# Two more warm matmuls ahead of a decoder layer's first product, six between its chunks, and later loads held behind a weight

## The chip, the cores and the metric

The kernel runs on the 8 cores of one Trainium2 chip. Every core works on one sequence of the batch, with the same program and its own data. The metric is the device time of one execution in microseconds (us): that of the slowest core.

## The reference

A decoder layer in float32, for a batch of 8 sequences with 512 tokens and 256 features: linear attention with a low-rank key and value path, cross attention over 512 context rows, and a feed-forward stage with four low-rank experts. Each is followed by a residual sum and a layer norm. The change lies in the very first products, the low-rank projection and the query projection of the linear attention:

```
q  = (x @ Wq + bq).reshape(b, t, H, DH)
kv = ((x @ Wd + bd) @ Wu + bu).reshape(b, t, H, 2 * DH)
k, v = (kv[..., :DH], kv[..., DH:])
q, k = elu(q) + 1, elu(k) + 1
context = einsum('bthd,bthe->bhde', k, v)
out = einsum('bthd,bhde->bthe', q, context) * z      # z: one over q . sum of k
x = layernorm(x + out.reshape(b, t, D) @ Wo + bo)
... cross attention and feed-forward, each with a residual sum and a layer norm
```

## The kernel before, in words

Each engine has an instruction list of its own, written by hand in the order in which it runs; semaphores tie the lists together. Matrices have their features on the 128 partitions, so the 256 features are C = 2 chunks. `xT` is the sequence, transposed; `w_dq` holds `Wd` (64 columns) and `Wq` (256 columns) side by side, and both come in two chunks, each with a semaphore of its own (`xT_in[c]`, `w_dq_in[c]`).

**Loads.** ScalarE issues the two chunks of `w_dq` and then `cols` (the biases) on its queue (L584, L585). SyncE issues all other loads on its queue, one after the other, with no wait between them (`load`, L361): `xT` in two chunks, `w_u`, `ctxT`, `w_k2`, `rows`, `x`, `w_v2`, `w_o`, `w_q2`, `loraB`, `w_o2`, `w_ga`. The trace calls `w_k2`, `w_v2` and `w_q2` `w_k`, `w_v` and `w_q`. After them SyncE waits for ScalarE's first part of the keys and issues copies inside the chip.

**TensorE.** It waits until VectorE has filled the tile `warm` and then multiplies that tile with itself seven times (`keep_warm`, L1048; the results land in PSUM bank 7 and are read by nobody). Then comes `project_half` (L1033) for each of the two chunks: each waits for its chunk of `w_dq` and of `xT`, and the two accumulate the low-rank product in bank 0. Behind them, in this order: the first half of the query projection (L1027), the up-projection with `w_u` (L1062), the second half of the query projection (L1027), the context products (L1071), which want the keys and values from ScalarE and VectorE, the products with the block-diagonal context (L1081), ahead of which TensorE also waits for `ctxT` and `w_k2`, the first key products of the cross attention (L1033 again), transposes (L1091), and the output projection (L1041), which wants `w_o`. A float32 product of 128x512 is two matmul rows in the trace, so "x2" in a row of L1033 is one product.

**GpSimd.** It builds constants first; the last and longest is a memset of `KS` (L455). Then it waits for `x` and `rows`, adds a bias row to `x` (L459), splits `loraB` (L477 to L480), and then waits for ScalarE's second part of the keys (L484). VectorE adds the attention's result to that `x` (L803).

Of the kernel before, what the change touches and what calls it, by code (L numbers as in the profile page):

```python
# [69 lines left out]
def decoder_layer(nc, d):  # L70
# [4 lines left out]
    NT, C, FC = T // P, D // P, F // P  # L75
# [23 lines left out]
    with ExitStack() as ctx:  # L99
# [3 lines left out]
        def sem(name):  # L103
            return ctx.enter_context(nc.semaphore(name))
# [111 lines left out]
        w_dq_in = [sem(f"w_dq_in{c}") for c in range(C)]  # L216
# [141 lines left out]
        @block.sync  # L358
        def _(sp):
            def load(dst, src, signal):  # L360
                sp.dma_start(dst, src).then_inc(signal, 16)  # L361

            def by_chunk(name):
                return d[name].rearrange("(c p) n -> p c n", p=P)

            for c in range(C):
                load(xT[:, c, :], xT_v[:, c, :], xT_in[c])
            load(w_u[:, :], d["attn_Wu"], w_u_in)
            load(ctxT[:, :, :], c_v, ctxT_in)
            load(w_k2[:, :, :], by_chunk("xattn_WkT"), w_k2_in)  # L370
            load(rows[:, :], d["rows"].partition_broadcast(P), rows_in)
            load(x[:, :, :], x_v, x_in)
            load(w_v2[:, :, :], by_chunk("xattn_WvT"), w_v2_in)
            load(w_o[:, :, :], by_chunk("attn_Wo"), w_o_in)
            load(w_q2[:, :, :], by_chunk("xattn_WqT"), w_q2_in)
            load(loraB[:, :], d["ffn_BT"], loraB_in)
            load(w_o2[:, :, :], by_chunk("xattn_WoT"), w_o2_in)
            load(w_ga[:, :, :], by_chunk("ffn_WgA"), w_ga_in)


            def stack_K(c, part, a):
                for t in range(NTERM):
                    if K_PART[t] == part:
                        sp.dma_start(KS[t * DH:(t + 1) * DH, a * HL + c:(a + 1) * HL:C, :],
                                     k_part[part][a * P // 2:(a + 1) * P // 2, c, :]).then_inc(KS_in[C * c + a], 16)

            def stack_Q(c, part, signal, count):
                sp.wait_ge(signal, count)
                for t in range(NTERM):
                    for a in range(1 - c, 2):  # L390
                        if Q_PART[t] == part:
                            sp.dma_start(QS[t * DH:(t + 1) * DH, a * HL + c:(a + 1) * HL:C, :],
                                         q_part[part][a * P // 2:(a + 1) * P // 2, c, :]).then_inc(QS_in[c], 16)

            for c in range(C):
                sp.wait_ge(khi_ready, c + 1)
                stack_K(c, 0, 0)
                sp.wait_ge(kmid_ready, c + 1)
                stack_K(c, 1, 0)
                sp.wait_ge(klo_ready, c + 1)  # L400
                stack_K(c, 2, 0)
                if c == 0:
                    for part in range(NSPLIT):
                        stack_K(c, part, 1)
            stack_Q(0, 0, qhi_ready, 2)
            stack_Q(0, 1, qmid_ready, 2)
            stack_Q(0, 2, qlo_ready, 2)
            for part in range(NSPLIT):
                stack_K(1, part, 1)
            stack_Q(1, 0, qhi_ready, 3)  # L410
            stack_Q(1, 1, qmid_pool, 1)
            stack_Q(1, 2, qlo_pool, 1)

            sp.wait_ge(setup_pool, SETUP_LORA)
            for t, w in enumerate(K_PART):
                sp.dma_start(lora_k[t * DH:(t + 1) * DH, :], loraB_part[w][:, :]).then_inc(lora_in, 16)

            sp.wait_ge(QS_in[1], 16 * 2 * NTERM)
            sp.wait_ge(mx_free, NT * (GH - 1) + 1)
            sp.wait_ge(V_done, KT)  # L420
            load(w_i[:, :].rearrange("p (c n) -> p c n", c=C), by_chunk("ffn_WiT"), w_i_in)
            load(w_out[:, :].rearrange("p (c n) -> p c n", c=FC), by_chunk("ffn_WoT"), w_out_in)

            for h in range(2):
                sp.wait_ge((fin_act, fin_dve)[h], NT // 2)
                sp.dma_start(out_v[:, 2 * h:2 * h + 2, :], fin[:, 2 * h:2 * h + 2, :]).then_inc(out_st, 16)
            sp.wait_ge(out_st, 16 * 2)
# [595 lines left out]
        def _(pe):  # L1023
# [7 lines left out]
            def project_half(bank, w, src, cols, c, done, rows=P):  # L1031

                ins = nc.tensor.matmul(ps[0:rows, bank, :], w[:, c, cols], src[:, c, :], start=(c == 0), stop=(c == C - 1))  # L1033
                if c == C - 1:
                    ins.then_inc(done, 1)
# [9 lines left out]
            def keep_warm(bank, n):  # L1045

                for _ in range(n):
                    nc.tensor.matmul(ps[:, bank, :], warm[:, 0:P], warm[:, :], start=True, stop=True)  # L1048


            pe.wait_ge(warm_ready, 1)
            keep_warm(7, 7)
            for c in range(C):
                pe.wait_ge(w_dq_in[c], 16)
                pe.wait_ge(xT_in[c], 16)
                project_half(0, w_d, xT, slice(0, RL), c, lat_done, RL)
# [436 lines left out]
```

## Time and profile before

| | |
|---|---|
| time, median of 3 runs | 148.62 us (147.57 to 148.75) |
| the profiled execution | 147.25 us |
| its span on the slowest core (core 2) | 145.3 us |
| spans of the 8 cores | 143.0 to 145.3 us |
| busy on core 2: TensorE, VectorE, ScalarE, GpSimd | 130.8, 99.3, 72.5, 64.7 us |
| chain that ended last, by engine | TensorE 71%, VectorE 14%, ScalarE 4%, DMA 4% |
| loads ahead of `ctxT`: `xT`, `w_dq`, `w_u` | 2 x 256, 2 x 160 and 130 KB |

The profile's page for core 2, in 40 slices of 3.63 us; the digits are tenths:

```profile
PE   6599999988988999999999999999979989999900
PEclk9959999999999999999999999999999999999985
DMA  4799600133223322691000000000000000000003
```

The first row is TensorE's busy share, the second the clock that it was granted (10 tenths are the full 2.4 GHz, 5 are 1.2 GHz), the third the busy share of the core's 16 DMA engines. The span is one core's time from its first to its last instruction; 147.25 - 145.3 = 1.95 us of the execution's time lie around it. Matmuls are pipelined: the duration of a row reaches into the next row.

### The profile page before, as it was taken

How to read it: one execution, taken by the hardware profiler on the slowest of the kernel's cores; microseconds unless marked ns; L12 is line 12 of the kernel's file. 1: busy time of each engine (PE TensorE's matmuls, PEld its weight loads, DVE VectorE, ACT ScalarE, POOL GpSimd, SP SyncE). 2: the span in 40 equal slices, each digit the busy share in tenths (PEclk: the TensorE clock that was granted, in tenths of full speed). 3: DMA queues.
4: the chain of work that ended last, by engine and by line, in shares of the span. 5: the costliest groups of instructions: out<-in, count | busy, mean ns of one | idle time of the engine just before them, and what ended most of it. 6: DMA issues, size and time to landing. Idle time of an engine off the chain costs nothing.

```text
span 145.3 us, 2164 instructions; the slowest of 8 cores (143.0 to 145.3 us)
## 1 busy us (share of the span) xinstructions
PE 130.8 (90%) x748; PEld 70.8 (49%) x748; DVE 99.3 (68%) x228; ACT 72.5 (50%) x105; POOL 64.7 (45%) x103
## 2 busy tenths in 40 slices
PE   6599999988988999999999999999979989999900
PEld 2034486655434564232333323324739964799900
DVE  2003766976996978779897984493561848999882
ACT  3016604174166778786868787672154016663030
POOL 6899950544734636154851600000047000999230
PEclk9959999999999999999999999999999999999985
DMA  4799600133223322691000000000000000000003
GB/s 117 206 274 283 180 0 0 51 100 108 103 99 107 106 95 56 170 373 37 0 5 0 0 0 0 0 5 0 0 0 5 2 0 0 0 0 5 0 0 144
DMA packets 8968, 9.55 MB, mean 66 GB/s; under 512 B 2237, under 2 KB 7613, under 8 KB 8958
## 3 DMA queue, kind: packets, MB, share of 16 engines
q1 hardware_dynamic: 8526, 9.09, 20.2%
q10 hardware_dynamic: 432, 0.33, 1.1%
q8 instruction: 6, 0.10, 0.3%
q14 instruction: 4, 0.03, 0.1%
HBM read 5.94 MB, written 0.52 MB: 45 GB/s over the span
## 4 chain that ended last, share of the span: by engine, by line
PE 71%; DVE 14%; ACT 4%; DMA 4%; issue 2%; POOL 2%; POOLq 1%; ACTq 0%; DVEq 0%
PE ps L1216 10%; PE ps L1177 10%; PE ps L1204 9%; PE ps L1347 8%; PE ps L1369 7%; DMA w_dq<-in_attn_Wdq 4%; PE ps L1187 3%; PE ps L1033 3%; DVE stats L732 3%; PE ps L1114 3%; PE ps L1027 2%; PE ps L1240 2%; PE ps L1359 2%; ACT QS L592 1%; PE ps L1071 1%
## 5 line engine op out<-in xcount | busy, mean ns | idle before, releaser
L820 DVE TENSOR_REDUCE nm<-ps 128x1 f32<-128x512 f32 x64 | 41.1, 687 | 7.8 <-PE ps L1177 7.8
L668 ACT ACTIVATE prob<-ps 128x1024 f32<-128x1024 f32 x32 | 32.1, 1023 | 10.9 <-PE ps L1204 10.8
L1177 PE MATMUL ps<-KS,QS 96*128 96x512 bf16 x64 | 21.5, 381 | 1.3 <-ACT QS L592 1.2
L1204 PE MATMUL ps<-QS,KS 99*128 99x512 bf16 x64 | 18.8, 380 | 0.7 <-ACT QS L592 0.7
L570 POOL TENSOR_TENSOR hid_part<-prob,hid_part 128x512 fp32r<-128x512 f32 x7 | 11.9, 1733 | 11.5 <-ACT hid_part L592 11.5
L1216 PE MATMUL ps<-prob,V 128*32 128x512 f32 x128 | 16.8, 604 | 0.0
L465 POOL TENSOR_TENSOR rstd<-vareps,half 128x2 f32<-128x2 f32 x4 | 2.8, 696 | 26.2 <-DVE vareps L738 26.1
L1177 PEld LDWEIGHTS ps<-KS,QS 96*128 96x128 bf16 x64 | 6.0, 96 | 16.7 <-DVE nm L820 10.4
L1369 PE MATMUL ps<-w_out_part,hid_part 128*128 128x256 f32 x96 | 12.5, 289 | 0.0
L1347 PE MATMUL ps<-x2T_part,w_i_part 128*128 128x256 f32 (+1 forms) x72 | 12.5, 327 | 0.0
L1369 PEld LDWEIGHTS ps<-w_out_part,hid_part 128*128 128x128 f32 x96 | 12.0, 189 | 0.3
L592 ACT ACTIVATE QS<-ps 3x1024 bf16<-3x1024 bf16 (+1 forms) x11 | 9.5, 862 | 4.5 <-PE ps L1141 2.2
L1048 PE MATMUL ps<-warm 128*128 128x512 bf16 x32 | 9.9, 434 | 1.2 <-DVE warm L725 1.2
L1347 PEld LDWEIGHTS ps<-x2T_part,w_i_part 128*128 128x128 f32 x72 | 10.2, 190 | 1.2 <-issue 0.2
L754 DVE SCALAR_TENSOR_TENSOR qT<-qexp,qT 128x512 f32<-128x512 f32 x2 | 1.6, 808 | 11.3 <-ACT qexp L597 11.3
L1204 PEld LDWEIGHTS ps<-QS,KS 99*128 99x128 bf16 x64 | 5.5, 98 | 7.2 <-issue 3.0
L999 DVE TENSOR_TENSOR prob<-prob,O 128x512 f32<-128x512 f32 x8 | 7.8, 971 | 0.3
L455 POOL MEMSET KS<- 3x8192 bf16 x1 | 6.9, 6920 | 0.1
L592 ACT ACTIVATE hid_part<-prob 128x512 fp32r<-128x512 f32 x7 | 4.4, 633 | 4.9 <-PE ps L1369 3.1
L523 POOL CAST nm_part<-nm 128x8 bf16<-128x8 f32 x6 | 1.2, 192 | 12.2 <-DVE nm L820 12.2
L592 ACT ACTIVATE attT<-ps 128x512 f32<-128x512 f32 (+1 forms) x6 | 2.9, 490 | 7.1 <-PE ps L1091 5.3
L1048 PEld LDWEIGHTS ps<-warm 128*128 128x128 bf16 x32 | 3.3, 107 | 5.5 <-issue 1.9
(192 smaller groups left out, 217.7 us busy)
## 6 DMA issues: line engine op xcount, KB each, us to landing
KS<-k_part SPq DMA_DIRECT2D x24, 64.0 KB, 2.6
QS<-q_part SPq DMA_DIRECT2D x18, 64.0 KB, 2.6
w_i<-in_ffn_WiT SPq DMA_DIRECT2D x1, 1024.0 KB, 6.4
w_out<-in_ffn_WoT SPq DMA_DIRECT2D x1, 1024.0 KB, 8.9
xT<-in_xT SPq DMA_DIRECT2D x2, 256.0 KB, 4.7
ctxT<-in_ctxT SPq DMA_DIRECT2D x1, 512.0 KB, 8.0
x<-in_x SPq DMA_DIRECT2D x1, 512.0 KB, 11.4
out<-x SPq DMA_DIRECT2D x2, 256.0 KB, 2.1
```

Of the source, the lines that this page charges most:

```text
L455: step(nc.gpsimd.memset(KS[ROWS:MROWS, :, :], 1.0))
L570: nc.gpsimd.tensor_tensor(hid_part[1][:, f % HID, :], hid[:, f, :], hid_part[0][:, f % HID, :].bitcast(F32), ALU.subtract).then_inc(hid_lo, 1)
L592: return nc.scalar.activation(dst, src, ACT.Copy)
L668: nc.scalar.activation(prob[:, u % PROBS, 2 * i:2 * i + 2, :], ps[:, SC[p % 2]:SC[p % 2] + 2, :], ACT.Exp, scale=SCALE).then_inc(exp_done, 1)
L820: nc.vector.reduce_max(nm[:, g % 2, t, j:j + 1], ps[:, RING_BANK["max", n], :], AX_X, negate=True)\
L999: nc.vector.tensor_tensor(hid[:, f, :], hid[:, f, :], t2[:, f % 2, :], ALU.add).then_inc(h_ready, 1)
L1048: nc.tensor.matmul(ps[:, bank, :], warm[:, 0:P], warm[:, :], start=True, stop=True)
L1177: nc.tensor.matmul(ps[:, bank, :], QS[0:ROWS, slot(g, j), chunk(t)], KS[0:ROWS, slot(g, j), :], start=True, stop=True).then_inc(mx_done, 1)
L1204: last = nc.tensor.matmul(ps[:, SC[p % 2] + a, :], KS[0:MROWS, head, chunk(kt)], QS[0:MROWS, head, :], start=True, stop=True)
L1216: last = nc.tensor.matmul(ps[32 * j:32 * j + 32, VALUE_BANK[g], :], V[:, kt, GH * g + j, :], prob[:, u % PROBS, j, :], start=(kt == 0), st ...
L1347: nc.tensor.matmul(ps[:, f % Z, ts], w_i_part[w][:, c * F + f * P:c * F + (f + 1) * P], x2T_part[a][:, c, ts], start=(n == 0 and c == 0 an ...
L1369: last = nc.tensor.matmul(ps[:, Z + j // 2, (j % 2) * D:(j % 2 + 1) * D], hid_part[a][:, f % HID, chunk(j)], w_out_part[w][:, f * D:(f + 1 ...
```

## The change

It has three parts. Ahead of the first product TensorE does nine warm matmuls, not seven. Between the two chunks of that product it does six more. And SyncE waits, behind the load of `w_u` and ahead of that of `ctxT`, until the second chunk of `w_dq` has landed; all loads behind that one are issued after it.

```
@@ SyncE @@
             for c in range(C):
                 load(xT[:, c, :], xT_v[:, c, :], xT_in[c])
             load(w_u[:, :], d["attn_Wu"], w_u_in)
+            sp.wait_ge(w_dq_in[C - 1], 16)
             load(ctxT[:, :, :], c_v, ctxT_in)
             load(w_k2[:, :, :], by_chunk("xattn_WkT"), w_k2_in)
             load(rows[:, :], d["rows"].partition_broadcast(P), rows_in)
@@ TensorE @@
             pe.wait_ge(warm_ready, 1)
-            keep_warm(7, 7)
+            keep_warm(7, 9)
             for c in range(C):
+                if c:
+                    keep_warm(7, 6)
                 pe.wait_ge(w_dq_in[c], 16)
                 pe.wait_ge(xT_in[c], 16)
                 project_half(0, w_d, xT, slice(0, RL), c, lat_done, RL)
```

On TensorE the start of the list read like this before, with what each row waits for (`warm` is the tile of the warm matmuls; here a product is one row):

```order
L1048 MATMUL ps<-warm 128x512 [waits warm_ready]
L1048 MATMUL ps<-warm 128x512 x6
L1033 MATMUL ps<-xT,w_dq 64x512 [waits xT_in0,w_dq_in0]
L1033 MATMUL ps<-xT,w_dq 64x512 [waits xT_in1,w_dq_in1]
L1027 MATMUL ps<-xT,w_dq 128x512 x2
L1062 MATMUL ps<-w_u,lat 128x512 [waits setup_dve,lat_ready,w_u_in]
```

and reads like this now (line numbers are one to three higher):

```order
L1049 MATMUL ps<-warm 128x512 [waits warm_ready]
L1049 MATMUL ps<-warm 128x512 x8
L1034 MATMUL ps<-xT,w_dq 64x512 [waits xT_in0,w_dq_in0]
L1049 MATMUL ps<-warm 128x512 x6
L1034 MATMUL ps<-xT,w_dq 64x512 [waits xT_in1,w_dq_in1]
L1028 MATMUL ps<-xT,w_dq 128x512 x2
L1065 MATMUL ps<-w_u,lat 128x512 [waits setup_dve,lat_ready,w_u_in]
```

The six stand between the two products and wait for nothing; the second product's wait comes after them. On SyncE, where each row is a load, the list now reads:

```order
L361 DMA xT<-in_xT 128x512 x2
L361 DMA w_u<-in_attn_Wu 65x512
L361 DMA ctxT<-in_ctxT 128x2x512 [waits w_dq_in1]
L361 DMA w_k<-in_xattn_WkT 128x2x256
L361 DMA rows<-in_rows 128x784
L361 DMA x<-in_x 128x1024
```

The order is that of before; the wait on `ctxT`'s row is new, and it holds everything behind it on this queue.

## Rows read from the trace of the kernel before

**Rows 1.** Spans and clocks of the cores, three of the eight:
```profile
core 0: 143.5 us, clock 0.992
core 2: 145.3 us, clock 0.973
...
core 7: 144.9 us, clock 0.992
```

**Rows 2.** Chain of waits of core 2: start us, us, what:
```profile
1.24 5.98 DMA w_dq<-in_attn_Wdq
```

**Rows 3.** Timeline, core 2, TensorE: start us, us, line, names, shapes, count [idle before]:
```profile
1.25 3.16 PE L1048 MATMUL ps<-warm 128*128 128x512 bf16 x7 [1.25 <-DVE warm L725]
4.64 1.07 PE L1033 MATMUL ps<-xT,w_dq 128*64 128x512 f32 x2 [0.23 <-DMA w_dq<-in_attn_Wdq]
7.26 1.58 PE L1033 MATMUL ps<-xT,w_dq 128*64 128x512 f32 x2 [1.55 <-DMA w_dq<-in_attn_Wdq]
...
17.16 2.05 PE L1071 MATMUL ps<-kv 128*128 128x129 f32 x16
19.12 2.17 PE L1081 MATMUL ps<-ctxbd,qT 128*128 128x136 f32 x16
...
24.08 3.62 PE L1041 MATMUL ps<-w_o,attT 128*128 128x256 f32 x16
...
29.25 1.03 PE L1048 MATMUL ps<-warm 128*128 128x512 bf16 x4
```

**Rows 4.** Timeline, core 0, TensorE:
```profile
4.60 1.09 PE L1033 MATMUL ps<-xT,w_dq 128*64 128x512 f32 x2 [0.19 <-DMA w_dq<-in_attn_Wdq]
7.23 1.07 PE L1033 MATMUL ps<-xT,w_dq 128*64 128x512 f32 x2 [1.54 <-DMA w_dq<-in_attn_Wdq]
...
15.21 2.04 PE L1071 MATMUL ps<-kv 128*128 128x129 f32 x16
```

**Rows 5.** Timeline, core 7, TensorE:
```profile
5.47 1.97 PE L1033 MATMUL ps<-xT,w_dq 128*64 128x512 f32 x2 [1.05 <-DMA w_dq<-in_attn_Wdq]
7.63 1.89 PE L1033 MATMUL ps<-xT,w_dq 128*64 128x512 f32 x2 [0.20 <-DMA w_dq<-in_attn_Wdq]
9.45 1.98 PE L1027 MATMUL ps<-xT,w_dq 128*128 128x512 f32 x4
...
16.88 2.05 PE L1071 MATMUL ps<-kv 128*128 128x129 f32 x16 [0.29 <-DVE kv L749]
```

**Rows 6.** Timeline, core 6, TensorE:
```profile
4.88 1.62 PE L1033 MATMUL ps<-xT,w_dq 128*64 128x512 f32 x2 [0.46 <-DMA w_dq<-in_attn_Wdq]
```

**Rows 7.** Stretches, core 2: us, busy by engine, granted clock, DMA share, GB/s:
```profile
0.00:7.26 7.26, 4.24 (x9) 1.08 (x10) 0.82 (x3) 1.49 (x2) 5.40 (x21) 1.00 0.62 162
7.66:11.00 3.34, 3.34 (x5) 1.18 (x4) 0.00 (x0) 0.68 (x1) 3.28 (x2) 0.50 0.99 272
```

**Rows 8.** Timeline, core 2, SyncE's queue: start us, us of issuing:
```profile
2.21 0.40 SPq L361 DMA_DIRECT2D ctxT<-in_ctxT  x1
2.66 0.47 SPq L361 DMA_DIRECT2D w_k<-in_xattn_WkT  x1
...
3.67 1.80 SPq L361 DMA_DIRECT2D x<-in_x  x1
...
7.01 0.84 SPq L361 DMA_DIRECT2D w_o<-in_attn_Wo  x1
```

**Rows 9.** Transfers, core 2: count, KB each, us from issue to landing:
```profile
x<-in_x SPq DMA_DIRECT2D x1, 512.0 KB, 11.4
...
w_k<-in_xattn_WkT SPq DMA_DIRECT2D x1, 256.0 KB, 8.9
...
w_o<-in_attn_Wo SPq DMA_DIRECT2D x1, 256.0 KB, 9.5
```

**Rows 10.** Timeline, core 2, GpSimd:
```profile
15.23 3.15 POOL L459 TENSOR_TENSOR x<-x,rows 128x256 f32<-128x256 f32 x4 [0.35 <-DMA x<-in_x]
...
26.84 1.16 POOL L484 TENSOR_TENSOR k_part<-kf,k_part 128x512 bf16<-128x512 f32 x1 [6.31 <-ACT k_part L592]
```

## The prediction for the changed kernel

> **What bounds the kernel now.** I read the spans of all cores first. The time is that of the slowest core, and the eight spans reach from 143.0 to 145.3 us: core 2 is last, core 7 is 0.4 us ahead of it, core 0 stands for the quick ones at 143.5 [rows 1]. So the question is what sets core 2 apart. The chain of waits of core 2 begins with a transfer: 5.98 us of it, until 7.22 us, is the second half of `w_dq` on its way, and from there the chain runs on TensorE [rows 2].
>
> The timelines of TensorE's matmuls show where the cores part. Core 2 starts the second product (the second row of L1033) at 7.26 us and the products of L1071 at 17.16 [rows 3]; core 0 starts the same two at 7.23 and 15.21 [rows 4]. They begin together and are 1.95 us apart eight microseconds later. From L1071 on nothing is different any more: 145.3 - 17.16 = 128.1 us on core 2, 143.5 - 15.21 = 128.3 on core 0, 144.9 - 16.88 = 128.0 on core 7 [rows 1, 3 to 5]. All that tells the cores apart lies ahead of L1071.
>
> What differs there is TensorE's clock. The granted clock of core 2 is 0.50, the 1.2 GHz level, over the whole stretch from 7.66 to 11.00 us [rows 7]. Ahead of it TensorE had nothing to do for 1.55 us [rows 3]. Core 0 waited 1.54 us in the same place and kept its speed [rows 4], so the gap alone does not settle it, but it is where the clock can be lost. Core 7 shows the other way to lose time: after its seven warm matmuls it stood idle for 1.05 us until `w_dq`'s first half came, and then both products took 1.97 and 1.89 us [rows 5] where core 0 took 1.09 and 1.07 [rows 4]. That is the lower level again, by the durations; the seven warm matmuls run at it on every core (3.16 us for 7, 0.45 each, against 1.03 for 4, 0.26 each, later) [rows 3]. Core 6 lies between: idle for 0.46 us, first product 1.62 us, so its clock rose while that product ran [rows 6].
>
> **The change, part by part.** *Two more warm matmuls ahead of the first product.* They start where the seven end, at 1.25 + 3.16 = 4.41 us [rows 3]. At 0.45 us each they end at 5.31, at 0.22 (half) at 4.86; I take 5.0 to 5.3. Where `w_dq`'s first half lands at 4.6 us (core 0) the first product is 0.3 to 0.7 us later, and that costs nothing by itself: the second product waits for 7.2 us anyway. On core 7 the half lands at about 5.4, so the two delay nothing and fill most of the 1.05 us gap [rows 5].
>
> *Six warm matmuls between the products.* At full clock 6 x 0.22 to 6 x 0.26 = 1.3 to 1.55 us, I take 1.4 [rows 3]; at the lower level 6 x 0.45 = 2.7. They lie in the 1.54 us gap, but they stand in TensorE's order: the second product cannot start before they end, even if its data is there. On a core whose clock is up: 5.0 + 1.07 + 1.4 = 7.5 us, against 7.23 before, so core 0 loses 0.25 us and ends near 143.75. On core 7, with the gap now 0.1 to 0.6 us, I take the first product to behave like that of core 6 (1.62 us): 5.47 + 1.62 + 1.4 = 8.5 us, less 0.1 of overlap of neighbours, 8.4. That is 0.8 us later than its 7.63 of before, but from there at full clock: core 0 needed 15.21 - 7.23 = 7.98 us from the second product to L1071, so L1071 starts at 16.4 instead of 16.88.
>
> *The loads behind `w_dq`.* SyncE now waits for `w_dq`'s second half before it issues `ctxT`, and ten loads stand behind that wait: `ctxT`, `w_k2`, `rows`, `x`, `w_v2`, `w_o`, `w_q2`, `loraB`, `w_o2`, `w_ga`. What may be gained: by 7.26 us core 2 had moved 162 GB/s x 7.26 us = 1.18 MB [rows 7], of which `xT`, `w_dq` and `w_u` are 0.96 MB (sizes in the table above); at most 0.2 MB was moved ahead of its turn, which at 272 GB/s [rows 7] is 0.8 us. So `w_dq` lands between 0 and 0.8 us earlier. I take 0.2, and it gains nothing on the path, since the warm matmuls end no sooner than 7.2. What may be lost: nothing to 5.0 us per load, since `ctxT` was issued at 2.21 and is now issued at about 7.2 [rows 2, 8]. The upper bound is covered. `w_k2` landed at 2.66 + 8.9 = 11.6 [rows 8, 9]; 5 us later is 16.6, and L1081 on core 2 wants it at 19.12 [rows 3]. `w_o` landed at 7.01 + 9.5 = 16.5, would be 21.5, and is wanted at 24.08 [rows 3, 8, 9]. `x` landed at 3.67 + 11.4 = 15.1, would be 20.1; GpSimd's bias add takes 3.15 us from 15.23 and the work behind it goes on until 26.84 - 6.31 = 20.53, so 2.15 us more; started at 20.1 both would end at 25.4, before the 26.84 at which GpSimd has its next work [rows 8 to 10]. So the wait on SyncE is free, with 1.4 us to spare at the very worst.
>
> The Trainium skill, "DMA: Bandwidth & Descriptors", section "Rules for kernel authors", says the opposite of this edit: issue a transfer early and wait on it late. By that rule the hold gives away cover; by the trace the cover given away is some that nobody used, and the sum stays as it is.
>
> *Sum.* The slowest core is then one like core 7: L1071 at 16.4, end at 16.4 + 128.3 = 144.7 us. The profiled execution took 147.25 us with a span of 145.3, so 1.95 us lie around the span: 146.65, or 0.6 us less than this execution. The runs shown have a median of 148.62, 1.4 us above the profiled one. In the profile all that differs between cores sits in the stretch that the change works on, so I take it that what differs between executions sits there too: a core that starts its second product as late as core 7 (0.4 us after core 2) and then loses its clock like core 2 would start L1071 at 17.16 + 0.4 = 17.5 and give 147.6 us, and a longer slow stretch gives more [rows 3, 5]. With the clock held on every core that surplus goes, and the time is 146.6 us in every run.
>
> **Rivals.** *The surplus stays.* The 1.4 us between profile and median come from elsewhere (a late start, late transfers). Then only the 0.6 us are gained: 148.62 - 0.6 = 148.0. For it: no profile shown explains 148.7. Against: after L1071 the cores agree within 0.3 us. The Trainium skill, "TensorE: Matmul & The Clock Gate", section "Part 1: The HAM clock gate", has a rule that comes out here too: it puts the cost of the ramp at under 1% of a typical span, which would be under 1.45 us of these 145.3. The trace does not bear that out on core 2, where L1071 is 1.95 us (1.3%) late.
>
> *Every core is up in time.* If the nine matmuls bring the clock up before 5.4 us on all cores, core 7 does its first product in 1.07 us and starts the second at 5.47 + 1.07 + 1.4 - 0.1 = 7.85 us [rows 4, 5]: L1071 at 15.8, end 144.1, time 146.05. With both halves of `w_dq` landing earlier too, all cores start it at about 7.2 as core 0 did: end 143.5, time 145.4.
>
> *Slower.* On a late core the clock may stay low through the first product and the six matmuls, which then delay the second product instead of filling a gap: 5.47 + 1.82 + 2.7 = 10.0 us. If it goes on as core 7 did before (16.88 - 7.63 = 9.25 us to L1071), L1071 is at 19.2, the end at 147.3 and the time 149.2, 1.4% above the profiled run, and 150.6 with the surplus of the median. It decides from the point where the six end after 17.16 - 7.98 = 9.2 us on any core. For it: core 7 was slow until 9.45 although it worked from 5.47. Against: cores 0, 2 and 6, which stood idle for 0.19, 0.23 and 0.46 us ahead of the first product, did it in 1.09, 1.07 and 1.62 us, so the clock was up by its end [rows 3, 4, 6].
>
> **How the numbers follow.** Forecast 0.54, every core up 0.12, surplus stays 0.26, slower 0.08. A measurement of this kernel can tell about 1% from no change, so faster is under 147.1 us: 0.54 + 0.12 = 0.66; within 1%: 0.26; slower: 0.08. Predicted is the forecast, 146.6 us; its own range is 146.1 to 147.1. The range goes from the best case, 145.4, to a little above the surplus case, 148.3, which leaves out the slower one and the upper edge of that case.
>
> **What will show it.** Right, if no core has a granted clock of 0.50 between 5 and 15 us, if the second product takes 1.07 us on every core and starts between 7.2 and 8.5, and if the spans lie within 143.5 to 144.8. The step on the loads is right if GpSimd's bias add starts later and its later wait for ScalarE is shorter but still there, and if L1081 and L1041 wait for no transfer. Wrong, if a second product starts after 9 us, or the six matmuls take 2.7 us on the slowest core, or `x` comes so late that the add into `x` on VectorE waits for GpSimd, or if the spans shrink but the runs stay at 148.

## The result, and the profile after

| | before | after |
|---|---|---|
| time, median (range), 4 runs each | 148.56 us (147.57 to 148.75) | 146.93 us (146.44 to 146.97) |
| ratio after to before, 95% interval | | 0.9896 (0.9848 to 0.9944) |
| the profiled execution, its slowest span | 147.25, 145.3 us (core 2) | 146.92, 144.9 us (core 2) |

The changed kernel is about 1% faster in this comparison; in two later ones the ratio was 0.9927 and 1.0006 (below). The ratios leave out executions in which a whole die ran longer at a lower clock and those more than 1.5% above their kernel's shortest, so they do not weigh long executions evenly, while times in us are medians of all.

The spans and mean granted clocks of the cores after the change:

```profile
core 0: 143.8 us, clock 0.993
core 1: 144.6 us, clock 0.994
core 2: 144.9 us, clock 0.984
core 3: 143.7 us, clock 0.992
core 4: 143.5 us, clock 0.991
core 5: 144.5 us, clock 0.993
core 6: 144.5 us, clock 0.989
core 7: 143.9 us, clock 0.982
```

The last core moved only from 145.3 to 144.9 us, and the quick ones became slower (core 0 from 143.5 to 143.8) [rows 1]. The gain of the median, 1.6 us, is mostly not in the profiled pair, which differ by 147.25 - 146.92 = 0.33 us. The rest lies in the executions of before that were longer than its profile, of which no trace was taken.

The page of core 2, three rows of the 40 slices, and the first row of the chain that ended last (share of the span by engine):

```profile
PE   6999999988988999999999999999979989999910
PEclk9999999999999999999999999999999999999985
DMA  3769940133233222790000000000000000000003
```

```profile
PE 78%; DVE 12%; ACT 3%; issue 3%; POOL 2%; POOLq 1%; DVEq 0%
```

The granted clock's 5 in the third slice is gone, and so are the DMA's 4% of the chain: on this core nothing waits for `w_dq` any more. The DMA row's two 9s have moved from the third and fourth slices to the fourth and fifth: the held loads now come in one block behind `w_dq`.

TensorE's timeline of core 2 (start, duration, engine, line, operation, count, idle time before; L1049, L1034 and L1074 are the lines 1048, 1033 and 1071 of before):

```profile
1.25 4.02 PE L1049 MATMUL ps<-warm 128*128 128x512 bf16 x9 [1.25 <-DVE warm L726]
5.20 1.97 PE L1034 MATMUL ps<-xT,w_dq 128*64 128x512 f32 x2
7.10 1.47 PE L1049 MATMUL ps<-warm 128*128 128x512 bf16 x6
8.50 1.07 PE L1034 MATMUL ps<-xT,w_dq 128*64 128x512 f32 x2
...
16.47 2.04 PE L1074 MATMUL ps<-kv 128*128 128x129 f32 x16
```

And of core 0:

```profile
5.20 1.07 PE L1034 MATMUL ps<-xT,w_dq 128*64 128x512 f32 x2
6.20 1.47 PE L1049 MATMUL ps<-warm 128*128 128x512 bf16 x6
7.60 1.07 PE L1034 MATMUL ps<-xT,w_dq 128*64 128x512 f32 x2
...
15.58 2.04 PE L1074 MATMUL ps<-kv 128*128 128x129 f32 x16
```

Against [rows 3 to 5]: the gap behind the warm matmuls is closed, the second product takes 1.07 us on both (and on the six other cores), and no row waits for a transfer. The first product still shows on which core the clock rises late: 1.97 us on core 2, the 1.2 GHz level by its duration, 1.07 on core 0. The granted clock does not show this: for 5.00 to 7.20 us on core 2 it reads 1.00. Where before the data of the second product came last, now the six warm matmuls do: SyncE on core 2, which waits for the same half of `w_dq`, goes on at 6.98 us, and the product starts at 8.50.

SyncE's issue of two held loads on core 2, and GpSimd's add and its later wait there:

```profile
6.98 0.40 SPq L361 DMA_DIRECT2D ctxT<-in_ctxT  x1
...
8.45 0.43 SPq L361 DMA_DIRECT2D x<-in_x  x1
```

```profile
17.14 3.31 POOL L460 TENSOR_TENSOR x<-x,rows 128x256 f32<-128x256 f32 x4 [2.25 <-DMA x<-in_x]
...
26.58 1.16 POOL L485 TENSOR_TENSOR k_part<-kf,k_part 128x512 bf16<-128x512 f32 x1 [4.09 <-ACT k_part L593]
```

`ctxT` is issued 4.77 us later than before, but `x` is there only 1.9 us later (17.14 against 15.23), since its own way to landing fell from 11.4 to 8.6 us [rows 8 to 10]. GpSimd's later wait shrank from 6.31 to 4.09 us and is still there.

### The profile page after: what moved, and what is told of

Its sections match the earlier page's. It is cut to its first block, busy times and chain, and to the rows that moved or that the text cites. A ratio compares the mean times of both kernels' runs of the same rounds, so it can differ in the third digit from the quotient of the medians.

```text
span 144.9 us, 2180 instructions; the slowest of 8 cores (143.5 to 144.9 us)
## 1 busy us (share of the span) xinstructions
PE 132.1 (91%) x756; PEld 71.2 (49%) x756; DVE 99.3 (69%) x228; ACT 72.5 (50%) x105; POOL 64.6 (45%) x103
## 4 chain that ended last, share of the span: by engine, by line
PE 78%; DVE 12%; ACT 3%; issue 3%; POOL 2%; POOLq 1%; DVEq 0%
PE ps L1219 10%; PE ps L1180 10%; PE ps L1207 9%; PE ps L1350 8%; PE ps L1372 7%; PE ps L1049 5%; PE ps L1034 4%; PE ps L1190 3%; DVE stats L733 3%; PE ps L1117 3%; PE ps L1028 3%; PE ps L1065 2%; PE ps L1243 2%; PE ps L1362 2%; ACT QS L593 1%
## 5 line engine op out<-in xcount | busy, mean ns | idle before, releaser
L1049 PE MATMUL ps<-warm 128*128 128x512 bf16 x40 | 12.2, 436 | 1.2 <-DVE warm L726 1.2
L1049 PEld LDWEIGHTS ps<-warm 128*128 128x128 bf16 x40 | 4.1, 108 | 8.1 <-issue 4.1
```

## The experiments

Each edit is against the changed kernel. The runs were made on three chips, where the kernel before had medians of 147.49, 149.11 and 148.65 us; times are compared on one chip only. The theory of the prediction: the time is that of the core that loses its clock ahead of L1071; the warm matmuls keep the clock, and the hold on the loads is worth nothing. The rivals: the six cost what they save, or the hold is what gains.

### First chip: the parts alone

**The hold alone.** Seven warm matmuls and none between, SyncE's wait kept.

```
-            keep_warm(7, 9)
+            keep_warm(7, 7)
             for c in range(C):
-                if c:
-                    keep_warm(7, 6)
```

> Seven warm matmuls and none between the products, as before; only SyncE's wait stays. Theory W (the warm matmuls make the gain, by keeping TensorE's clock up): the gap between the products stays, at least one core runs its second product in more than 1.4 us, and the time is that of before, 147.8 to 148.9 us. Theory H (the hold makes it: w_dq lands sooner when nothing competes, so the gap closes): 146.6 to 147.3 us, and every second product takes 1.07 us.

Measured: 146.45 us, ratio 0.9888 (0.9826 to 0.9951). The slowest core was core 1 at 144.6 us; the seven others ended at 142.7 to 143.8. Core 1's first two products:

```profile
5.10 3.84 PE L1034 MATMUL ps<-xT,w_dq 128*64 128x512 f32 x4 [0.68 <-DMA w_dq<-in_attn_Wdq]
```

So the hold gains by itself, which the theory had at nothing: the time is near that of theory H, a little below its range. Yet two cores (1 and 7) still did both products at the lower level, as theory W had it. The second half of `w_dq` took 5.59 us to landing in the mean over the cores, against 5.83 before: 0.24 us sooner.

**The warm matmuls alone.** Nine and six, no wait on SyncE.

```
-            sp.wait_ge(w_dq_in[C - 1], 16)
```

> Nine and six warm matmuls, without SyncE's wait. Theory W: 146.4 to 147.0 us, as the changed kernel or up to 0.5 us less, since GpSimd's bias add starts near 15.2 us again and no longer stretches VectorE's rows on ctxbd and qT at 17 us. Theory H: 148 us or more, as before.

Measured: 146.9 us, ratio 0.9927 (0.989 to 0.9964). Every second product took 1.07 us, starting at 7.27 to 8.25. The warm matmuls do keep the clock without the hold, and gain about as much as the hold does alone. The two gains don't add up in the whole change. That can be because both remove the same loss, or because something in the pair costs; the next two runs test the second.

**Nine ahead, none between, with the wait.**

```
             for c in range(C):
-                if c:
-                    keep_warm(7, 6)
```

> The changed kernel without the six between the products: nine warm matmuls and SyncE's wait. Theory W in full (the six are needed): in the gap left before the second product, 0.3 to 1 us, at least one core loses its clock, and the time is 147.3 to 148.5 us. Theory N (the nine bring the clock up and the six only delay): second products start at 6.6 to 7.9 us, the slowest L1071 near 15.8, and the time is 145.8 to 146.4 us.

Measured: 145.62 us (145.41 to 145.74), ratio 0.9843 (0.9788 to 0.9897), the best on this chip and a little below the range of theory N. The eight spans were 142.3 to 143.3 us. Core 1, whose gap was the longest:

```profile
5.13 1.07 PE L1034 MATMUL ps<-xT,w_dq 128*64 128x512 f32 x2
7.14 1.07 PE L1034 MATMUL ps<-xT,w_dq 128*64 128x512 f32 x2 [0.94 <-DMA w_dq<-in_attn_Wdq]
```

The clock outlasts the gap that the six were to fill (0.94 us at most here), so in this execution they would only delay.

**Nine ahead, twelve between, with the wait.**

```
                 if c:
-                    keep_warm(7, 6)
+                    keep_warm(7, 12)
```

> The changed kernel with twelve warm matmuls between the products, not six. If the six stand on the path that sets the end, six more move every second product by 6 x 0.23 = 1.4 us: starts at 8.8 to 9.9 us, time 148.2 to 148.5 us. If they fill a wait for w_dq, the second products move by less than 0.5 us and the time stays under 147.4 us.

Measured: 147.97 us, ratio 1.0026 (0.9993 to 1.0059): the whole gain is gone, though the time is a little below the range expected for six on the path. Core 7:

```profile
6.65 2.76 PE L1049 MATMUL ps<-warm 128*128 128x512 bf16 x12
9.35 1.07 PE L1034 MATMUL ps<-xT,w_dq 128*64 128x512 f32 x2
```

Six more take 2.76 - 1.47 = 1.29 us, and the slowest spans are 145.8 to 146.4 us, 1.3 above those of nine and six without the wait on this chip (144.5 to 145.1). Beside the kernel with none between, from which it differs in nothing else, the twelve cost 147.97 - 145.62 = 2.35 of their 2.76 us. So the matmuls between the products lie on the path nearly one for one. Six with the wait were not run on this chip; that they cost their part follows from these two and is measured on the third chip.

### Second chip: how many ahead, and repeats

**Nine ahead alone.** Neither the six nor the wait.

```
-            sp.wait_ge(w_dq_in[C - 1], 16)
...
-                if c:
-                    keep_warm(7, 6)
```

> Nine warm matmuls alone: no six, no wait on SyncE. If the two extra matmuls carry the clock and the hold only brings the second half of w_dq 0.3 us sooner (5.6 against 5.9 us to landing in the runs so far), the time is 145.8 to 146.4 us and every second product takes 1.07 us. If the hold is needed as well, because without it the gap ahead of the second product stays long enough for some core to lose its clock, single cores end at 145 us or later and the time is 147.0 to 148.5 us.

Measured: 148.0 us, ratio 0.9884 (0.9843 to 0.9924), in the range of the second expectation. In the profile core 1 was last at 146.5 us:

```profile
5.11 1.07 PE L1033 MATMUL ps<-xT,w_dq 128*64 128x512 f32 x2
8.29 1.93 PE L1033 MATMUL ps<-xT,w_dq 128*64 128x512 f32 x2 [2.11 <-DMA w_dq<-in_attn_Wdq]
```

A gap of 2.11 us, behind a product that had run at full clock, lost it; gaps of up to 1.58 us on the seven other cores did not. This is the case at which the hold and the six aim: a late second half. What they add to the nine is not told by the times on this chip: the changed kernel took 147.42 us, but has the higher ratio (0.9927, below).

Core 4 of the same profile shows something that the theory lacked. It began L1071 at 15.12 us, among the earliest, and ended at 145.6, so 130.5 us later, not 128.1. TensorE's rows:

```profile
15.12 2.04 PE L1071 MATMUL ps<-kv 128*128 128x129 f32 x16
...
69.64 0.61 PE L1187 MATMUL ps<-identb,nm_part 128*3 128x128 bf16 x8 [2.36 <-POOL nm_part L529]
```

The 2.36 us were lost at 67 to 70 us, far behind the change, in a wait for GpSimd's `nm_part`.

**Eleven ahead, none between, with the wait.**

```
-            keep_warm(7, 9)
+            keep_warm(7, 11)
             for c in range(C):
-                if c:
-                    keep_warm(7, 6)
```

> Eleven warm matmuls ahead of the first product, none between, with SyncE's wait: the idle stretch is filled ahead of the first product, where a late first product costs nothing until 6.1 us. They end at 5.3 to 6.0 us, the first product at 6.4 to 7.4, and the second half of w_dq lands at 6.4 to 7.2. If that is right, no core idles long enough to lose its clock and the time is 145.4 to 145.9 us, as with nine. If the first product now delays the second on the late cores, 146.0 to 146.6 us.

Measured: ratio 0.9877 (0.9808 to 0.9945) from three executions of 146.46 to 148.32 us; all second products at full clock. Neither range of the expectation holds all three, and no gain over nine can be read from them.

**The hold alone again, and the changed kernel again**, on this chip.

> SyncE's wait alone, with seven warm matmuls, once more in more rounds. If the hold truly gains by itself, 0.985 to 0.995 of before, with now and then a core at 144.5 us or more, but none at 146. If the first result was luck with few executions, 0.995 to 1.003.

> The changed kernel itself on the chip of these runs, as the measure for the others: 146.5 to 147.1 us, with the slowest core at 144.4 to 145.1 us in every execution. It should come out 1.0 to 1.4 us above the kernel without the six, and not below the hold alone.

Measured: the hold alone 147.77 us, ratio 0.9895 (0.9848 to 0.9942); the changed kernel 147.42 us, 0.9927 (0.9878 to 0.9975). Both gains are there again. Both expectations were missed in part: one execution of the hold alone had a core at 146.4 us, and 5 of 12 executions of the changed kernel had one at 146.7 us or more. Under the hold alone four cores of eight lost their clock (core 3 here):

```profile
5.79 1.07 PE L1034 MATMUL ps<-xT,w_dq 128*64 128x512 f32 x2 [1.52 <-DMA w_dq<-in_attn_Wdq]
7.38 1.97 PE L1034 MATMUL ps<-xT,w_dq 128*64 128x512 f32 x2 [0.52 <-DMA w_dq<-in_attn_Wdq]
```

In the changed kernel all eight second products took 1.07 us; on cores 1 and 2 they still waited 0.36 and 0.35 us for `w_dq` behind the six.

### Third chip: is it better without the six?

**Nine, none between, with the wait, again; two between; the changed kernel.** The first has the edit shown above, the second has `keep_warm(7, 2)` for `keep_warm(7, 6)`, the third none.

> Nine matmuls ahead, none between, SyncE's wait kept, beside the changed kernel on the same chip. Theory A (the six lie on the path and the nine with the wait already keep the clock): second products start at 6.3 to 7.2 us at 1.07 us each on all cores, slowest span 143.3 to 143.8, time about 1 us below the changed kernel, ratio to before 0.98 to 0.985. Rival B (without the six a gap of over 1 us still loses the clock on some core in some executions, as on core 1 of the kernel with nine and no wait): at least one second product at 1.9 us or more, slowest span 145 or more, time as the changed kernel or above it, with a wider spread of its runs.

> Nine ahead, two between in place of six, SyncE's wait kept. Two cost about 0.5 us where they do not hide: the second product of a core with its first product at 5.20 + 1.07 us cannot start before 6.8. Theory A (the six lie on the path, price by number): second products start at 6.8 to 7.3 us, slowest span 143.5 to 144.0, time 0.8 to 1.2 us below the changed kernel. Rival B (two are too few to keep the clock over what is left of the gap): a second product at 1.9 us on some core, slowest span over 145.

> The changed kernel as it is, so that the others of this call stand beside it on one chip. Both theories: second products at 1.07 us on all cores, starts 7.3 to 8.5 us, slowest span 144.5 to 145.2, ratio to before 0.985 to 0.995.

Measured: none between 146.36 us, ratio 0.9836 (0.978 to 0.9893); two 146.81, 0.9872 (0.9816 to 0.9927); six, the changed kernel, 148.88, 1.0006 (0.996 to 1.0052). Theory A held for the order of the three, and all 24 second products took 1.07 us; with none between they started at 7.01 to 7.73 us, later than expected. Twice nine ahead with the wait and none between was the best kernel of its chip. The ratios may overstate what the six cost: the four shortest executions of each kernel, 145.91 to 146.61 us with none and 147.07 to 147.65 with six, lie 1.0 to 1.2 us (0.7 to 0.8%) apart. Whether long ones come more often with the six (6 of 10 executions under 150 us, beside 1 of 5) is not told by so few. The expectation for the changed kernel was missed: 8 of its 12 runs had a slowest span of 146.5 to 148.8 us, which its profile (slowest 145.1) doesn't show. The profile of the kernel without the six caught an execution of that length. Its core 0 was last with 146.8 us, although it began L1072 (line 1071 of before) at 14.98:

```profile
14.98 2.04 PE L1072 MATMUL ps<-kv 128*128 128x129 f32 x16
...
69.32 0.61 PE L1188 MATMUL ps<-identb,nm_part 128*3 128x128 bf16 x8 [2.54 <-POOL nm_part L530]
```

Busy time by engine on that core in stretches of 3 us, with the granted clock behind the engines, then the DMA share and GB/s:

```profile
65.00:68.00 3.00, 1.78 (x13) 0.41 (x5) 2.70 (x6) 1.90 (x2) 1.66 (x2) 1.00 0.88 295
68.00:71.00 3.00, 1.68 (x15) 0.82 (x19) 0.72 (x2) 1.02 (x1) 2.69 (x7) 0.97 0.14 51
71.00:74.00 3.00, 3.00 (x12) 0.58 (x5) 1.10 (x2) 1.11 (x2) 1.89 (x3) 0.50 0.00 0
```

And what GpSimd waited for, with SyncE's issue of that transfer:

```profile
66.26 0.61 POOL L554 CAST w_i_part<-w_i 128x512 fp32r<-128x512 f32 x1 [6.37 <-DMA w_i<-in_ffn_WiT]
```

```profile
58.55 0.51 SPq L361 DMA_DIRECT2D w_i<-in_ffn_WiT  x1
```

The weight `w_i` (1 MB) was issued at 58.55 us and landed at 66.2. GpSimd's list has the split of `w_i` ahead of the small `nm_part` that TensorE wants, so TensorE stood for 2.54 us; its clock then fell to 0.50 from 71 to 74 us. The same loss of clock, at a second place. The changed kernel's profile on this chip has the wait too: 1.22 us on its last core, core 6, and 0.95 on core 2. SyncE issues `w_i` 0.12 to 0.14 us behind 48 copies of 0.6 us each that stand in its queue one behind the other from about 23 us on; with their start and single longer ones its issue moved between 53.7 and 58.6 us from core to core and run to run.

**The same, with `rows` and `x` loaded first behind the wait.**

```
             sp.wait_ge(w_dq_in[C - 1], 16)
-            load(ctxT[:, :, :], c_v, ctxT_in)
-            load(w_k2[:, :, :], by_chunk("xattn_WkT"), w_k2_in)
             load(rows[:, :], d["rows"].partition_broadcast(P), rows_in)
             load(x[:, :, :], x_v, x_in)
+            load(ctxT[:, :, :], c_v, ctxT_in)
+            load(w_k2[:, :, :], by_chunk("xattn_WkT"), w_k2_in)
```

> Nine ahead, none between, SyncE's wait kept, and behind it rows and x are loaded ahead of ctxT and w_k. x then lands at about 11 us, before GpSimd is through with its constants, so its add starts at about 14.9 instead of 15.5 to 17.6. Theory C (the add beside VectorE's short rows stretches them, and costs up to 0.5 us on a core where it hits the row of ctxbd or of qT): the row of ctxbd takes 0.22 on all cores, some row of qT may be stretched instead; time 0 to 0.4 us below the kernel with nine and none between. Rival D (the stretched rows are off the path of the slowest core): no difference beyond 0.2 us. If ctxT or w_k came too late for L1084's products (17 us and more), these would wait for a transfer; expected is that they land by 14 us.

Measured: 147.59 us, ratio 0.9886 (0.984 to 0.9931), above the 0.9836 of the order that it changes, though the intervals overlap. Theory C missed; theory D can't be told from this. GpSimd's add did start earlier (14.95 to 15.82 us), but its four parts last 2.8 to 3.6 us, so it now ran beside VectorE's rows for the block-diagonal context (`ctxbd`) on every core, which took 0.45 to 0.65 us in place of 0.23. And `w_k` came too late on two cores (core 6):

```profile
18.35 1.86 PE L1082 MATMUL ps<-ctxbd,qT 128*128 128x136 f32 x14 [0.79 <-DMA w_k<-in_xattn_WkT]
```

With `x` at the back, as the changed kernel has it, no core waited for `w_k`, and on four cores of the kernel with none between `x` landed behind VectorE's rows (18.2 to 19.7 us), and those took 0.23.

## Why the prediction held, and where it missed

146.6 us were predicted and 146.93 measured, with the range 145.4 to 148.3 around it.

- **What bounds the kernel: right for the profile, not for every run.** The clock lost ahead of L1071 set the slowest core of before, and the change ended that: none of 40 second products in the five profiles with nine ahead and six or twelve between ran at the lower level, nor any of 16 in the two with nine, none and the wait. That is what the profiles show; most of the gain is not in them (last point). The step "from L1071 on nothing is different any more" failed. It held for the cores shown; after the change core 6 needed 144.5 - 15.47 = 129.0 us from there, and the 0.6 us too many are the second of these rows:

```profile
65.45 0.61 POOL L554 CAST w_i_part<-w_i 128x512 fp32r<-128x512 f32 x1 [4.43 <-DMA w_i<-in_ffn_WiT]
```

```profile
68.53 0.61 PE L1190 MATMUL ps<-identb,nm_part 128*3 128x128 bf16 x8 [0.62 <-POOL nm_part L530]
```

  That wait was 2.36 and 2.54 us in later profiles. Core 0 of before had it too, for 0.21 us: the row was there to be read and was not looked for.
- **The nine: right.** Predicted to end at 5.0 to 5.3 us; the first product starts at 4.99 to 5.20 on all cores, and never waits.
- **The six: right in length, but their place on the path was undervalued.** 1.4 us were taken and 1.47 measured on every core; core 0 was to lose 0.25 us and end at 143.75, and lost 0.3 (143.8). The sum had them on the slowest core's path (8.4 us), but did not ask what that core would do without them: its second half of `w_dq` is there at about 7.0 us and its product starts at 8.50. Without them the four quickest runs on the third chip took 145.91 to 146.61 us, with them 147.07 to 147.65.
- **The slowest core: right by two errors that cancel.** Forecast: first product at 5.47 for 1.62 us, second at 8.4, L1071 at 16.4, end 144.7. Measured on core 2: 5.20 for 1.97, then 8.50, 16.47 and 144.9. The wait for `w_dq`'s first half, taken over from core 7 of before, was gone; the clock rose later than on core 6 of before. The forecast of 144.7 us was thus in part luck. The rival in which every core is up in time did not come: cores 1, 2 and 5 needed over 1.5 us for the first product. Nor did the slower one: the six ran at 0.245 us each everywhere.
- **The hold "gains nothing on the path": wrong.** It was to bring `w_dq`'s second half 0.2 us earlier, and brings it 0.1 to 0.4 (means over the cores: 5.59 to 5.66 us to landing in four profiles with the wait, and 5.83 and 5.99 in two without, from the result and the first chip; 5.91 to 6.10 in three with and 6.24 in one without on the second chip). But alone it is worth 1.1% on two chips. The Trainium skill's rule ("DMA: Bandwidth & Descriptors", section "Rules for kernel authors") is to issue early and wait late, which speaks against the hold; here the measurement decides for it. That the early loads took bandwidth from the one that TensorE waits for is likely, by these landings, and not shown. What 0.1 to 0.4 us change in the long executions is not shown by a profile either: in the lists of spans, before had in 28 of 65 runs a slowest core of 146.5 us or more with a granted clock of 0.985 or more, and no run with the wait, the nine, or both had one.
- **The held loads are covered: right for TensorE, not free for VectorE.** Neither L1084 nor the output projection waited for a transfer; `x` came 1.9 us later, not the 5 of the bound. The missed term is what GpSimd's add, now moved, runs beside. VectorE's row on core 6, where it does, and on core 7, where `x` lands after it:

```profile
16.93 0.76 DVE L768 TENSOR_SCALAR ctxbd<-blockmask,ps 128x8 f32<-128x8 f32 x1
```

```profile
17.27 0.23 DVE L768 TENSOR_SCALAR ctxbd<-blockmask,ps 128x8 f32<-128x8 f32 x1
```

  It cost core 2, the slowest, an idle 0.32 us of TensorE ahead of L1084. Before, the add lay beside such rows on other cores.
- **The surplus of the median: right in the first comparison, not "in every run", and its mechanism not shown.** Time less the slowest span is 1.7 to 2.3 us in all runs of all kernels, so the surplus sits in spans, as the step had it, and the first runs of the changed kernel all lie at 146.4 to 147.0. But 1.4 of the 2.0 us that were forecast hang on this step, and no profile shows a long execution of before. The granted clock of 0.985 or more in 28 of them is not that of a core that loses its clock like core 2 (0.973); core 7, slow in its first two products, has 0.992, so a late first half of `w_dq` would fit, and which it was stays open. Of the changed kernel's executions on the second chip 5 of 12 had a slowest span of 146.5 us or more, on the third 8 of 12. Two profiles of other kernels reach that length: with nine alone the last core lost its time ahead of L1071, in the gap of 2.11 us, and with nine, none and the wait it lost it behind `w_i`. As the gap does not occur in the changed kernel's profiles, the wait behind `w_i` is the likelier cause of its long executions; it is not shown.

## What to carry to other kernels

A core that waits with an idle TensorE can pay twice, once for the wait and once for the clock (here 1.5 to 1.9 us), so the gaps ahead of the first products are worth closing; but warm matmuls belong where data is certainly not there yet, and those that end after the data arrived are a delay (here 2.35 us for twelve). Try holding the loads that nobody needs yet behind the one that is waited for, and then look at what the later landings run beside. With a time that is the maximum over cores, read every core from the repaired place to the end: a second wait of the same size may be hidden in the others.

## What the runs showed of the hardware

- **Where the clock was kept and where lost.** With nine warm matmuls ahead, gaps of 1.58 and 1.62 us in front of the second product kept it, one of 2.11 lost it; with seven ahead, it was lost where both products had to wait (1.52 and 0.52 us, or 0.93 and 1.40), but the gap alone does not tell: behind 0.23 and 1.55 us core 2 of before lost it, behind 0.19 and 1.54 core 0 kept it. A loss cost 1.5 to 1.6 us from the second product to the context products (9.52 to 9.62 us against 7.98) with the hold alone and 1.9 on core 2 of before. The Trainium skill, "TensorE: Matmul & The Clock Gate", section "Part 1: The HAM clock gate", has the cost of the ramp at under 1% of a typical span; these losses are 1.0 to 1.3% of 145 us, so slightly more. As the time is that of the last core, the kernel can pay it when one of eight cores does.
- **VectorE and GpSimd hold each other up.** Beside GpSimd's adds (four in 3.3 us) VectorE's row for `ctxbd` took up to 0.81 us for 0.23, and that of `qT` up to 1.28 for 0.68, and one of the adds took 1.25 us where the three others took 0.73. Neither of these VectorE rows grew by more than one add. The Trainium skill, "SBUF — State Buffer", section "Who interferes with whom", says that the two share a port pair, for which a VectorE instruction contends if it has two SBUF inputs or runs in a two-port mode, and that, for the two-port modes, whoever issues first has the pair for the whole instruction while the other is fully blocked. By that rule a row waits at most for the rest of one add, and the trace agrees: the rows grew by 0.60 us at most. In which mode they ran no run here shows.
- **SyncE's queue is a resource.** Its copies cost 0.58 to 0.59 us of issue each, with single ones of up to 2.4 us, back to back over 30 us. What stands last in it, the 1 MB of `w_i`, is late by all that.
